# The order of the down and up products at the start of a step, in the expert retrieval of a two-layer block

**Trace summary.** One profiled execution on the slowest core, in us unless ns is written; L12 is line 12 of the kernel. 1 busy time (PEld: TensorE's weight loads), 2 busy tenths in 40 slices (PEclk: granted clock), 3 DMA queues, 4 the chain that ended last, 5 costly groups with the idle time before them and its releaser, 6 DMA issues. The chain is left out here.

```text
span 2808.9 us, 68884 instructions
## 1 busy us (share of the span) xinstructions
PE 2566.5 (91%) x27206; PEld 2034.1 (72%) x27206; DVE 1719.4 (61%) x5327; ACT 792.3 (28%) x1779; POOL 212.7 (8%) x289
## 2 busy tenths in 40 slices
PE   7998889889679999969999958899999999999999
PEld 4655555555479999848878756688888787878887
DVE  3676666666422222236777735977778777777783
ACT  3434444334211111113333324222222222222210
POOL 1011111111100000022212100000000000000000
PEclk9999999999689999979999979999999999999999
DMA  5122222221122222143333340000000000000000
GB/s 192 38 50 45 45 45 43 43 43 35 27 89 91 69 83 76 36 116 96 98 96 100 90 176 15 2 13 13 10 5 13 14 13 14 13 14 9 9 10 13
DMA packets 112564, 140.69 MB, mean 50 GB/s; under 512 B 25957, under 2 KB 101810, under 8 KB 111010
## 3 DMA queue, kind: packets, MB, share of 16 engines
q1 hardware_dynamic: 101922, 103.65, 13.6%
q0 software_dynamic: 10368, 33.04, 3.9%
HBM read 99.89 MB, written 36.76 MB: 49 GB/s over the span
## 5 line engine op out<-in xcount | busy, mean ns | idle before, releaser
L1519 PE MATMUL dbank<-g,u_s 128*128 128x256 f32 x1792 | 417.7, 388 | 26.0 <-issue 14.3
L1535 PE MATMUL dbank<-xnT_d,dT 128*128 128x256 f32 x1792 | 410.2, 382 | 6.6 <-ACT g L1332 6.6
L1519 PEld LDWEIGHTS dbank<-g,u_s 128*128 128x128 f32 x1792 | 341.6, 193 | 94.7 <-issue 37.3
L1535 PEld LDWEIGHTS dbank<-xnT_d,dT 128*128 128x128 f32 x1792 | 343.5, 192 | 59.3 <-ACT g L1332 7.9
L391 DVE TENSOR_REDUCE mx<-bankse 112x4 f32<-112x1500 f32 x128 | 220.2, 1720 | 202.9 <-PE bankse L501 202.7
L1332 ACT ACTIVATE g<-dbank 128x512 f32<-128x512 f32 x224 | 133.3, 596 | 532.7 <-PE dbank L1535 532.7
L319 ACT ACTIVATE probs<-bankse 125x1792 f32<-125x1792 f32 x96 | 159.8, 1664 | 331.3 <-PE bankse L516 331.3
L785 PE MATMUL ebank<-rowsT,w_s 128*128 128x224 f32 x1280 | 250.6, 354 | 0.1
L785 PEld LDWEIGHTS ebank<-rowsT,w_s 128*128 128x128 f32 x1280 | 240.1, 191 | 0.7 <-issue 0.4
L1484 DVE TENSOR_TENSOR g<-wbank,g 128x512 f32<-128x512 f32 x224 | 144.1, 685 | 103.4 <-PE wbank L1555 96.3
L1555 PEld LDWEIGHTS wbank<-hotw,hotp 64*128 64x128 bf16 x10752 | 141.9, 92 | 41.0 <-issue 34.3
(11 more groups left out here) (240 smaller groups left out, 3785.6 us busy)
## 6 DMA issues: line engine op xcount, KB each, us to landing
ct<-in_ctxT SPq DMA_DIRECT2D x32, 375.0 KB, 3.4
ct_c<-in_ctxT SPq DMA_DIRECT2D x32, 375.0 KB, 3.3
cn<-in_ctx SPq DMA_DIRECT2D x32, 375.0 KB
disp_d<-zeros POOLq DMA_DIRECT2D x8, 1120.0 KB, 16.7
rows<-disp_d SPq DMA_DIRECT2D x40, 224.0 KB, 2.6
eout_d<-y POOLq DMA_DIRECT2D x40, 224.0 KB, 2.8
w_s<-in_w SPq DMA_DIRECT2D x8, 1024.0 KB, 6.3
x_d<-x SPq DMA_DIRECT2D x64, 112.0 KB, 6.4
```

What stands on the lines that cost most here:

```text
L1519: mm = pe.matmul(bU[:, h * 2 * P:(h + 1) * 2 * P], u_s[:, c, h * 128:(h + 1) * 128], g[:, s, c, :], start=c == 0 and h == 0, stop=c == NC ...
L1535: mm = pe.matmul(bD[u][:, cc * 2 * P:(cc + 1) * 2 * P], dT[:, h, c, :], xnT[:, s, h, :], start=h == 0, stop=h == DH - 1)
```

**Starting point.**

| what | us |
|---|---|
| time, median of 3 (2807.93 to 2809.57) | 2808.86 |
| the profiled execution: its own time | 2810.58 |
| the profiled execution: span | 2808.9 |
| TensorE matmuls busy (91% of the span) | 2566.5 |
| VectorE busy (61%) | 1719.4 |
| ScalarE busy (28%) | 792.3 |
| up products (L1519), 1792 matmuls: busy, idle before them | 417.7, 26.0 |
| down products (L1535), 1792 matmuls: busy, idle before them | 410.2, 6.6 |

**Computes.**

```python
def _L1_ffn_ref(x, w_q, keys, expert_down, expert_up, norm_w):
    ...
    fs, pk = jax.lax.top_k(all_sc, K)
    fi = jnp.take_along_axis(all_idx, pk, axis=-1)
    wd = expert_down[fi]
    wu = expert_up[fi]
    hidden = jax.nn.gelu(jnp.einsum('btd,bthkd->bthk', xn, wd), approximate=False)
    hidden = hidden * jax.nn.relu(fs)
    return jnp.einsum('bthk,bthkd->btd', hidden, wu)
```

**Modification.** In a step that has both `k` and `up`, the down products of beat 0 are issued ahead of the up products of beat 0; in beats 1 to 7 the order stays. The up products of beat 0 raise a new semaphore, `u_first`, and the first gelu of a step waits for it, because it writes the part of `g` that those products read. The code of the two groups moves into the functions `sums` and `products`.

```diff
                             act.wait_ge(d_ps, at_u + 1)
+                            if n == 0 and u == 0:
+                                free(act, u_first, d.b - 1)
                             act.activation(g[:, d.slot(2), c:c + 2, :].rearrange("p c t -> p (c t)"), bD[u][:, 0:4 * P], ACT.Gelu).then_inc(g_done, 1)
...
+            def sums(up, n):
+                s = up.slot(2)
+                if n == 0:
+                    pe.wait_ge(w_done, (up.b + 1) * GO)
+                    free(pe, y_done, up.b)
+                for c in range(n * CG, (n + 1) * CG):
+                    for h in range(DH):
+                        mm = pe.matmul(bU[:, h * 2 * P:(h + 1) * 2 * P], u_s[:, c, h * 128:(h + 1) * 128], g[:, s, c, :],
+                                       start=c == 0 and h == 0, stop=c == NC - 1 and h == DH - 1)
+                if n == 0:
+                    mm.then_inc(u_first, 1)
+                if n == GO - 1:
+                    mm.then_inc(u_ps, 1)
+
+            def products(k, n):
+                s = k.slot(2)
+                for u in range(2):
+                    at_u = (k.b * GO + n) * 2 + u
+                    if n == 0 and u == 0:
+                        if isinstance(k.b, int) and k.b == 0:
+                            pe.wait_ge(table_in, 32)
+                        pe.wait_ge(xnT_done, k.b + 1)
+                    free(pe, g_done, at_u - 1)
+                    for cc in range(2):
+                        c = n * CG + 2 * u + cc
+                        for h in range(DH):
+                            mm = pe.matmul(bD[u][:, cc * 2 * P:(cc + 1) * 2 * P], dT[:, h, c, :], xnT[:, s, h, :], start=h == 0, stop=h == DH - 1)
+                    mm.then_inc(d_ps, 1)
+
             def step(p, k, w, up):
                 for n in range(GO):
+                    if k and n == 0:
+                        products(k, n)
                     if up:
...
+                        sums(up, n)
+                    if k and n > 0:
+                        products(k, n)
                     if up and n == GO - 1:
```

More of the change, by code:

```diff
@@ L1259, in retrieve @@
         (stat_done, xl_done, xn_done, xt_ps, xnT_done, sim_ps, sim_done, val_done, idxf_done, cab_done, cabf_done, kin_done,
-         kt_ps, pc_done, kt_done, hp_done, hw_done, w_ps, w_done, d_ps, g_done, u_ps, y_done, y_ps, oT_done, oc_done) = (
+         kt_ps, pc_done, kt_done, hp_done, hw_done, w_ps, w_done, d_ps, g_done, u_first, u_ps, y_done, y_ps, oT_done, oc_done) = (
              sem(n + "_p") for n in (
                  "stat_done xl_done xn_done xt_ps xnT_done sim_ps sim_done val_done idxf_done cab_done cabf_done kin_done "
-                 "kt_ps pc_done kt_done hp_done hw_done w_ps w_done d_ps g_done u_ps y_done y_ps oT_done oc_done").split())
+                 "kt_ps pc_done kt_done hp_done hw_done w_ps w_done d_ps g_done u_first u_ps y_done y_ps oT_done oc_done").split())
         vchain, achain, gchain = sem("vchain_d"), sem("achain_d"), sem("gchain_d")
```

**After the run.**

| | before, us | after, us |
|---|---|---|
| time, median of 6 runs each (lowest to highest) | 2809.22 (2807.87 to 2812.93) | 2799.48 (2794.41 to 2801.76) |
| the profiled execution: its own time | 2810.58 | 2801.73 |
| the profiled execution: span | 2808.9 | 2800.0 |

What follows compares the result with a forecast made beforehand. The prediction took the matmul engine to set the last stage's time, losing it at step starts. Eight steps gaining 1.18 us each, 9.4 us off the 2809.22 us before, gave 2800.0 us, between 2797.0 and 2805.0.

Steps and rivals of the forecast that it cites:

- the pause is the scaling: Start of a last-stage step: up products wait 0.91 us for VectorE's last scaling; 16 down products would fill it.
- The gain of a plain step: Last stage, step start: 0.91 us of idle time plus some 0.27 us of slow start, 1.18 us per step.
- the loop's returns: Three returns wait 14.3 us for issue, not scaling; expected unchanged, with the slow start moved to the down products.
- The way to slower: At three returns slow start hits both groups, 8.9 us; one-hot work costs as much again: 2811 us; slower had chance 0.04.
- the gelu's new wait: Gelus wait for the up products; both could run at about 2117.0, against 2117.92 for the later one before.
- the one-hot work on VectorE: Factors ready at 2114.60, before the weight products; in the slower case, 1 us closer, it holds the engine somewhere.
- the sum: Last stage: seven steps of the counted waits and the one ahead of them, 8 x 1.18 = 9.4 us.

**Why the prediction was right.**

The main cause is shown: at the start of eight of the twelve steps that have both groups TensorE stood idle for 0.91 us until VectorE had scaled the last hidden values, and started slowly after it (3.72 us for a group that takes 3.45 in a stream). Down products that need no scaling now run there, and a plain step shrank from 76.36 to 75.19 us. The kernel went from 2809.22 to 2799.48 us, and 2800.0 had been predicted, with a range of 2797.0 to 2805.0.

- That the pause is the scaling and would be filled completely: right. With half of the last scaling left out, in the old order, the pause fell from 0.91 to 0.31 us and the step to 75.77 us. With only 8 of the 16 down products ahead, the plain step was 75.19 us, as with all 16.
- The gain of a plain step, 1.18 us in eight steps, 9.4 us: right. The trace shows 1.17 us in seven and 1.26 us at the loop's first entry, 9.5 us in sum.
- That the loop's returns would not gain: right. The three steps with a return took 245.31 and 245.90 us in sum in the two profiles with down products ahead there, and 244.85 to 247.72 us in the four with the old order. The way to slower that the prediction feared, a slow start spread over two groups at a return, did not come either: after the change the first group of the first return took 5.68 us and the second 3.45.
- That the gelu's new wait and the one-hot work on VectorE would hold nothing up: right. After the change the later gelu ended 0.6 us nearer to the step's transposes than before, and the one-hot factors were ready 2.05 us before they were read; no new wait of TensorE stands in the profile after.
- What the sum left out: the first step with up products. The waits were counted from 1900 us on, with one step ahead of that, and this step begins at 1801 us. There the pause was 2.08 us, since VectorE was late with the picks and with the scaling behind them, and 1.69 us more were lost afterwards at half clock. It gained 4.03 us in the traces; with the new order in that step alone the kernel took 2807.44 against 2811.40 us. The mechanism was the same one, and the sum should have been some 13.5 us (9.5 + 4.0).
- Why 2800.0 us was met so closely in spite of that: partly by luck. By the full sum of 13.5 us the kernel would have come to 2795.7 us, below the predicted range; the measured gain, 9.7 us with an interval of 7 to 15, does not exclude it. From the start of the last stage's first step with up products to that of its last but one the profile after is 15.3 us shorter, but its whole span only 8.9: the code ahead of the stage's first step with up products took 3.5 us longer in the profile after, and the last up products took 30.87 instead of 27.89 us. The change gives neither of them other work, and both vary with either order. The last score product of the first stage starts between 724.6 and 727.9 us in six profiles, which covers 3.3 of the 3.5 us. The last up products follow a pause of 1.39 us in five profiles and took 27.89 us in two of them, one of each order, and 29.56 (old order), 30.81 and 30.87 us (new order) in the others. Whether the change makes the slow case more frequent is not shown. The two kernels that keep nearly the whole change, with 8 products ahead and with the old order at the loop's head, had medians 12.7 and 13.2 us below that of the kernel before.

What stays open is why the clock falls at the last pause in some executions and not in others.

**What to carry to other kernels.**

Where a step of a software pipeline begins with the stage that depends on the step before, look for a group in the same step that depends on nothing recent and put it first; it need only be longer than the pause, and the new dependency that it makes (here the gelu's on the up products) has to land on an engine with time to spare. Count the pauses over the whole stage, its first steps with their fill included, since the longest pause may stand there. Here a pause was worth its length plus the slow start after it, and more where the clock fell.

**What the runs showed of the hardware.**

Pauses of 0.91 us left TensorE's clock alone: in the kernel before it was granted in full (1.00) from 1808 to 2180 us, a stretch with four of them. Behind the one of 2.08 us, which had 1.20 us of waiting and three transposes before it, the clock fell. The windows of the kernel before around that pause (stretch: its us, busy us and count of PE, PEld, DVE, ACT and POOL, granted clock, DMA share, GB/s):

```profile
1801.00:1803.00 2.00, 0.36 (x3) 0.12 (x2) 2.00 (x4) 0.59 (x1) 0.00 (x0) 1.00 0.00 0
...
1804.40:1805.40 1.00, 1.00 (x4) 0.76 (x3) 0.93 (x4) 0.00 (x0) 0.00 (x0) 0.50 0.00 0
...
1806.40:1807.40 1.00, 1.00 (x4) 0.78 (x4) 1.00 (x3) 0.00 (x0) 0.00 (x0) 0.54 0.00 0
1807.40:1808.40 1.00, 1.00 (x6) 0.90 (x5) 0.96 (x5) 0.00 (x0) 0.00 (x0) 1.00 0.00 0
```

The engine is at work again from 1803.44, but the granted clock drops to 0.50, which is the 1.2 GHz level, only behind that, for about 3 us, and the group takes 5.41 instead of 3.72 us. With the same pause cut to 1.49 us (the last scaling halved) and to 0.36 us (8 products ahead) the group took 3.72 us. A like case stands 10 us earlier in all six profiles, in either order: a group of 16 down products that follows a pause of 1.87 or 1.88 us, with a wait of 1.7 to 1.9 us shortly before it, takes 5.41 us. In the kernel before, where the granted clock was 0.50 from 1794.4 to 1796.4 us:

```profile
1792.91 5.41 PE L1535 MATMUL dbank<-xnT_d,dT 128*128 128x256 f32 x16 [1.87 <-ACT g L1332]
```

At the end of the kernel after the same is seen at a pause of 1.39 us, in windows of the same columns:

```profile
2765.00:2768.00 3.00, 3.00 (x9) 2.34 (x8) 0.00 (x0) 0.00 (x0) 0.00 (x0) 0.50 0.24 80
2768.00:2771.00 3.00, 3.00 (x11) 2.46 (x10) 0.00 (x0) 0.00 (x0) 0.00 (x0) 0.68 0.00 0
2771.00:2774.00 3.00, 3.00 (x15) 2.64 (x15) 0.00 (x0) 0.00 (x0) 0.00 (x0) 1.00 0.00 0
```

The kernel before has the same pause there and no drop.

The slow start at full clock did not grow with the pause: in the chains of waits a group of 16 took 3.72 us behind a pause of 0.31 us and behind one of 0.91. Behind the small weight products, with no pause at all, it took 3.65 us, and behind another group of its kind 3.45.

A return of the loop costs TensorE 4.3 to 5.0 us in all profiles, in either order, in which it waits for nothing that the profile shows, and its first group then takes 5.2 to 6.7 us where it has 16 products (3.7 us where 8 were put ahead), part of it at half clock. The Trainium skill, "Runtime: NRT & Kernel Launch", section "Instruction fetch mechanics", says that a taken branch whose target is outside the fetched pages has to wait for the target to be fetched. That the wait stayed when the order was changed agrees. So does the kernel before, in whose trace the 5 us of the first return's wait (2186 to 2191 us) have two packets of instructions in the queue q8, while the 140 us from 2200 to 2340 us have 16; that TensorE waits for them is not shown.
